# Cross-attention layers: PSUM banks shared in one ring for each reading engine, and the keys' high part subtracted on GpSimd

## The diff under test

The five banks for maxima, exponents and preparation, and `misc`, become two rings in the order in which they are used: three banks for all that VectorE reads (maxima, normalised tokens, queries, outputs, mask), four for all that ScalarE reads (exponents, preparation, placed maxima). The bank of the outputs stays by itself. TensorE waits, before it fills a bank, for the reader of the bank's last content, and small products wait by name for the product they build on. For contexts from the third on (18 pieces in all), ScalarE copies the key product a second time, whole, into `k_rest`, and GpSimd subtracts the high part there; before, VectorE did so from PSUM. ScalarE copies a prepared piece in its own slot, before in the slot behind it, and VectorE reads small products in the slot in which they are made.

```diff
-        max_ps = [bank(f"max_ps{r}") for r in range(3)]
-        exp_ps = [bank(f"exp_ps{r}") for r in range(2)]
-        o_ps, prep_ps, misc = bank("o_ps"), bank("prep_ps"), bank("misc")
+        dve_ps = [bank(f"dve_ps{r}") for r in range(3)]
+        act_ps = [bank(f"act_ps{r}") for r in range(4)]
+        o_ps = bank("o_ps")
+        first_ps = act_ps[3]
...
-            norm, normalized, xn, xn_copy, q, split = 5, 8, 15, 16, 17, 18
-        TURNED, DIVIDE, BACK, BACK_COPY, PRODUCT, ADD = 4, 5, 9, 10, 13, 14
+            norm, normalized, xn, q = 5, 8, 15, 17
+        TURNED, BACK, PRODUCT = 4, 9, 13
...
+        def dve_uses(b, s):
+            uses = [("max", n, i) for n, i in maxima_at(b, s)]
+            if b > lo:
+                uses += [(w, b - 1) for w, at in (("turned", TURNED), ("back", BACK), ("product", PRODUCT)) if s == at]
+            if asks(b):
+                uses += [(w, b + 2) for w, at in (("xn", Slots.xn), ("q", Slots.q)) if ask_slot(b, s) == at]
+            if turns_mask(b, s, MASK_TURN):
+                uses += [("mask", 0), ("mask", 1)]
+            return uses
+
+        def act_uses(b, s):
+            uses = [("exp", b, s)] if runs(b) else []
+            if prepared_at(b, s) is not None:
+                uses.append(("prep", b + 2, prepared_at(b, s)))
+            if placed_at(b, s):
+                uses.append(("place",) + placed_at(b, s))
+            return uses
...
                 def low(n):
                     for j, (c0, w) in enumerate(COLS):
+                        if n > 1:
+                            pool.wait_ge(xs.full_out, (n - 2) * 3 + j + 1)
+                            nc.gpsimd.tensor_tensor(k_rest[:, c0:c0 + w], k_rest[:, c0:c0 + w], k_parts[:, 0, c0:c0 + w],
+                                                    ALU.subtract).then_inc(xs.rest_out, 1)
                         pool.wait_ge(xs.mid_out, n * 3 + j + 1)
...
+                def act_bank_free(use):
+                    k = at_act[use] - len(act_ps)
+                    if k >= 0:
+                        what, n, i = act_ring[k]
+                        if what == "exp":
+                            pe.wait_ge(xs.exp_out, n * SLOTS + i + 1)
...
-                    after(pe, xs.max_out, n * MAXES + i - 2)
+                    dve_bank_free(("max", n, i))
...
-                    after(pe, xs.exp_out, n * SLOTS + i - 1)
-                    out = exp_ps[i % 2][0:k, 0:4 * S]
+                    act_bank_free(("exp", n, i))
+                    out = act_bank(("exp", n, i))[0:k, 0:4 * S]
...
                         ins = nc.scalar.copy(k_parts[:, 0, c0:c0 + w], bank[:, 0:w])
+                        if n > 1:
+                            ins.then_inc(xs.prep_out, 1)
+                            act.wait_ge(xs.low_out, n * 3)
+                            nc.scalar.copy(k_rest[:, c0:c0 + w], bank[:, 0:w]).then_inc(xs.full_out, 1)
+                            return
...
-                        if prepared_at(b, s - 1) is not None:
-                            prep(b + 2, prepared_at(b, s - 1))
+                        if prepared_at(b, s) is not None:
+                            prep(b + 2, prepared_at(b, s))
...
-                        if part_at(b, s - 2) is not None:
-                            k_less_high(b + 2, part_at(b, s - 2))
```

More of the change, by code:

```diff
@@ L262, in __init__ @@
         self.prep_out = sem("prep_out")
+        self.full_out = sem("full_out")
         self.rest_out = sem("rest_out")
@@ L391, with turn_mask, copy_mask @@
     WHOLE = 10
-    def turn_mask(self, nc, banks):
-        halves = [bank[:, :].bitcast(BF16) for bank in banks]
-        for ch in range(CH):
+    def turn_mask(self, nc, bank, part):
+        out = bank[:, :].bitcast(BF16)
+        for ch in range(*((0, self.WHOLE) if part == 0 else (self.WHOLE, CH))):
             k, at = chunk_keys(ch), ch % self.WHOLE
-            mm = nc.tensor.transpose(halves[ch // self.WHOLE][0:k, at * S:at * S + S], self.mask_q[:, ch * P:ch * P + k],
-                                     self.sh.ident_bf[0:S, 0:S])
-        return mm
[L402 to L406, removed]
+            mm = nc.tensor.transpose(out[0:k, at * S:at * S + S], self.mask_q[:, ch * P:ch * P + k], self.sh.ident_bf[0:S, 0:S])
+        return mm
+    def copy_mask(self, nc, bank, part):
+        turned = bank[:, :].bitcast(BF16)
+        if part == 0:
+            return nc.vector.tensor_copy(self.mask_k[:, 0:self.WHOLE, :].rearrange("k c q -> k (c q)"), turned[:, 0:self.WHOLE * S])
+        nc.vector.tensor_copy(self.mask_k[:, 10, :], turned[:, 0:S])
+        return nc.vector.tensor_copy(self.mask_k[0:LASTK, 11, :], turned[0:LASTK, S:2 * S])
     def load_ctx(self, sp, A, n):
@@ L474, in bank @@
             return c.enter_context(nc.psum_tensor(f"x{layer}_{name}", [P, 512], F32))
-        max_ps = [bank(f"max_ps{r}") for r in range(3)]
-        exp_ps = [bank(f"exp_ps{r}") for r in range(2)]
-        o_ps, prep_ps, misc = bank("o_ps"), bank("prep_ps"), bank("misc")
-        def prep_bank(n, m):
-            return (prep_ps, exp_ps[0], exp_ps[1])[m % 3] if n < 2 else prep_ps
-        misc_mm, misc_out = sem("misc_mm"), sem("misc_out")
+        dve_ps = [bank(f"dve_ps{r}") for r in range(3)]
+        act_ps = [bank(f"act_ps{r}") for r in range(4)]
+        o_ps = bank("o_ps")
+        first_ps = act_ps[3]
+        small_mm, small_out = sem("small_mm"), sem("small_out")
+        place_mm, place_out = sem("place_mm"), sem("place_out")
         once, bo_in, bo_scaled = sem("once"), sem("bo_in"), sem("bo_scaled")
-        ONCE = 2
         first = None if masked else First(nc, ctx, c, sh)
-        weight_banks = max_ps
+        weight_banks = dve_ps
         SPACED = (1, 4, 7, 10, 14, 22, 26, 30, 34)
         class Slots:
-            norm, normalized, xn, xn_copy, q, split = 5, 8, 15, 16, 17, 18
-        TURNED, DIVIDE, BACK, BACK_COPY, PRODUCT, ADD = 4, 5, 9, 10, 13, 14
[L502 to L512, removed]
+            norm, normalized, xn, q = 5, 8, 15, 17
+        TURNED, BACK, PRODUCT = 4, 9, 13
         def turns_mask(b, s, at):
             return layer == 0 and b == hi - 1 and s == at
-        MASK, MASK_TURN, MASK_COPY = HALF, HALF + 6, HALF + 8
+        MASK, MASK_TURN = HALF, HALF + 6
         MOE_NORM = HALF + 4
@@ L589, in of_slot, with act_bank, dve_bank, prep_bank @@
             return f, s // 2, 4 * f + 2 * (s % 2)
+        def dve_uses(b, s):
[14 more added lines that the diff above has]
+            return uses
+        slots = [(b, s) for b in range(lo - 1, hi) for s in turn_slots(b)]
+        act_ring = [use for b, s in slots for use in act_uses(b, s)]
+        dve_ring = [use for b, s in slots for use in dve_uses(b, s)]
+        dve_ring += [(w, hi - 1) for w in ("turned", "back", "product")]
+        first_uses = [] if masked else [("xn", lo), ("q", lo), ("xn", lo + 1), ("q", lo + 1)]
+        at_act = {use: k for k, use in enumerate(act_ring)}
+        at_dve = {use: k for k, use in enumerate(dve_ring)}
+        small_at = {use: k for k, use in enumerate(first_uses + [use for use in dve_ring if use[0] != "max"])}
+        place_at = {use: k for k, use in enumerate(use for use in act_ring if use[0] == "place")}
+        def act_bank(use):
+            return act_ps[at_act[use] % len(act_ps)]
+        def dve_bank(use):
+            return first_ps if use in first_uses else dve_ps[at_dve[use] % len(dve_ps)]
+        def prep_bank(n, m):
+            return act_ps[m % 3] if n < 2 else act_bank(("prep", n, m))
         with nc.Block() as block:
@@ L692, in prep @@
                             pe.wait_ge(xs.rest_out, n * 3 + m - 5)
-                    elif m <= 3 or m >= 7:
-                        pe.wait_ge(xs.prep_out, n * PREP + m)
-                    else:
-                        pe.wait_ge(xs.rest_out, n * 3 + m - 3)
+                    else:
+                        act_bank_free(("prep", n, m))
+                        if m == 3:
+                            pe.wait_ge(xs.prep_out, n * PREP + 3)
                     if m == 0:
@@ L711, in prep, with dve_bank_free, small_read @@
                     mm.then_inc(xs.prep_mm, 1)
-                def misc_free(use):
-                    after(pe, misc_out, at_misc[use])
+                def act_bank_free(use):
[4 more added lines that the diff above has]
+                            pe.wait_ge(xs.exp_out, n * SLOTS + i + 1)
+                        elif what == "place":
+                            pe.wait_ge(place_out, place_at[act_ring[k]] + 1)
+                        elif 3 <= i < 6:
+                            pe.wait_ge(xs.full_out, (n - 2) * 3 + i - 2)
+                        else:
+                            pe.wait_ge(xs.prep_out, n * PREP + i + 1)
+                    elif layer == 0:
+                        pe.wait_ge(xs.prep_out, 2 * PREP)
+                        pe.wait_ge(small_out, len(first_uses))
+                def dve_bank_free(use):
+                    if use in first_uses:
```

(85 more changed lines are left out.)

37 lines of the change are left out of this document (18 added, 19 removed).

## The computation

```python
def _L0_xattn_ref(x1, x2, wq, wk, wv, wo, bo):       # x1: layernorm(x), x2: ctx_1024
    q = (x1 @ wq.T).reshape(b, n, HEADS, HEAD_DIM).transpose(0, 2, 1, 3)
    k = (x2 @ wk.T).reshape(b, m, HEADS, HEAD_DIM).transpose(0, 2, 1, 3)
    v = (x2 @ wv.T).reshape(b, m, HEADS, HEAD_DIM).transpose(0, 2, 1, 3)
    dots = jnp.einsum('bhnd,bhmd->bhnm', q, k) * SCALE
    attn = jax.nn.softmax(dots, axis=-1)
    out = jnp.einsum('bhnm,bhmd->bhnd', attn, v)
    return out.transpose(0, 2, 1, 3).reshape(b, n, DIM) @ wo.T + bo
# _L1_xattn_ref: the same with a mask on the logits, and no bias

x = x + jnp.tanh(g_xattn[0]) * _L0_xattn_ref(_layernorm(x), ctx_1024, ...)
x = x + jnp.tanh(g_ffn[0]) * _L0_ffn_ref(_layernorm(x), ...)
x = x + jnp.tanh(g_xattn[1]) * _L1_xattn_ref(_layernorm(x), ctx_1024, ctx_1024, mask, ...)
x = x + jnp.tanh(g_ffn[1]) * _L1_ffn_ref(_layernorm(x), ...)
```

## Where the time went without the edit

| | us |
|---|---|
| median of 3 runs | 703.27 |
| lowest and highest of them | 701.34, 716.07 |
| the profiled execution, its own time | 700.54 |
| span of its slowest core (core 6) | 698.8 |
| spans of cores 0 to 3 | 685.8 to 687.1 |
| busy on core 6: TensorE matmul, VectorE, ScalarE, GpSimd | 626.6, 463.4, 397.4, 139.2 |

### One profiled run, no edit

The page is one execution under the profiler, slowest core; times in us unless marked ns, Lnnn a source line. Parts: engine busy times, 40 slices in busy tenths (PEclk is TensorE's granted clock), DMA queues, the critical chain, the costliest instruction groups (busy, mean ns, idle before and its releaser), DMA issues. The chain is left out here.

```text
span 698.8 us, 14509 instructions; the slowest of 8 cores (685.8 to 698.8 us)
## 1 busy us (share of the span) xinstructions
PE 626.6 (90%) x5141; PEld 379.7 (54%) x5141; DVE 463.4 (66%) x1366; ACT 397.4 (57%) x1016; POOL 139.2 (20%) x197
## 2 busy tenths in 40 slices
PE   5599999999998699999982899999999986998996
PEld 3335555555554366666650255565555543666776
DVE  4387777777786278888885977777787833554322
ACT  3315666666677457777760056666666663685541
POOL 3110101101001066776750001001000001800000
PEclk9766888888999989999995579999999997899999
DMA  5996081385632600000002021713700002500000
GB/s 139 187 211 145 23 192 49 86 176 114 171 81 65 128 1 1 2 1 2 1 2 70 0 70 22 176 22 79 169 1 2 1 2 82 161 1 2 1 1 13
DMA packets 32792, 46.39 MB, mean 66 GB/s; under 512 B 12350, under 2 KB 19654, under 8 KB 32720
## 3 DMA queue, kind: packets, MB, share of 16 engines
q1 hardware_dynamic: 30760, 44.67, 26.5%
q10 hardware_dynamic: 1960, 0.79, 0.7%
HBM read 34.74 MB, written 10.31 MB: 64 GB/s over the span
## 5 line engine op out<-in xcount | busy, mean ns | idle before, releaser
L904 ACT ACTIVATE x_probs<-x_exp_ps 128x400 f32<-128x400 f32 (+1 forms) x384 | 185.2, 506 | 105.8 <-PE x_exp_ps L764 99.5
L736 PE MATMUL x_max_ps<-x_k_st,x_q_st 96*100 96x512 bf16 (+1 forms) x384 | 163.5, 436 | 17.9 <-DMA x_q_st<-x_q_dram 12.5
L973 DVE CUSTOM_DVE_ANT_0 x_piece_masked<-x_max_ps,x_mask_q 100x512 bf16<-100x512 f32 (+1 forms) x192 | 118.8, 656 | 39.1 <-PE x_max_ps L736 36.2
L976 DVE TENSOR_REDUCE x_max_parts<-x_max_ps 100x1 f32<-100x512 f32 (+1 forms) x192 | 116.1, 653 | 38.7 <-PE x_max_ps L736 36.9
L764 PE MATMUL x_exp_ps<-x_q_st,x_k_st 102*128 102x200 bf16 (+1 forms) x768 | 135.1, 260 | 5.5 <-ACT x_probs L904 4.8
L764 PEld LDWEIGHTS x_exp_ps<-x_q_st,x_k_st 102*128 102x128 bf16 (+1 forms) x768 | 71.9, 102 | 66.8 <-ACT x_probs L904 20.5
L736 PEld LDWEIGHTS x_max_ps<-x_k_st,x_q_st 96*100 96x100 bf16 x384 | 51.2, 134 | 74.2 <-issue 26.4
L778 PE MATMUL x_o_ps<-x_probs,x_v 128*18 128x200 f32 x1536 | 88.3, 350 | 1.6 <-ACT x_probs L904 1.6
L760 PE MATMUL x_exp_ps<-x_mask_k,ident_bf 128*128 128x400 bf16 x192 | 65.5, 341 | 3.7 <-ACT x_probs L904 3.7
L648 POOL TENSOR_TENSOR x_k_parts<-x_k_rest,x_k_parts 128x512 bf16<-128x512 f32 (+1 forms) x24 | 26.3, 1103 | 163.6 <-ACT x_k_parts L889 163.6
L778 PEld LDWEIGHTS x_o_ps<-x_probs,x_v 128*18 128x18 f32 x1536 | 36.4, 99 | 29.7 <-issue 16.0
(11 more groups left out here) (257 smaller groups left out, 934.2 us busy)
## 6 DMA issues: line engine op xcount, KB each, us to landing
x_k_st<-x_k_dram SPq DMA_DIRECT2D x42, 361.0 KB, 8.1
x_k_dram<-x_k_parts SPq DMA_DIRECT2D x24, 361.0 KB, 5.4
x_ctx_raw<-in_ctx SPq DMA_DIRECT2D x8, 704.0 KB
x_k_st<-x_k_dram SPq DMA_DIRECT2D x12, 180.5 KB, 5.6
x_q_st<-x_q_dram SPq DMA_DIRECT2D x42, 50.0 KB, 2.4
moe_w<-in_L_ffn_w SPq DMA_DIRECT2D x1, 2048.0 KB, 10.7
x_q_dram<-x_q_par SPq DMA_DIRECT2D x7, 150.0 KB, 1.9
cell_Wq<-in_L_ffn_Wq SPq DMA_DIRECT2D x1, 384.0 KB
```

The lines of the kernel that those rows point to most:

```text
L736: nc.tensor.matmul(max_ps[i % 3][0:S, 0:w], q_st[r][0:SPLIT, h // 2, (h % 2) * S:(h % 2) * S + S], k_st[r][0:SPLIT, h // 2, c0:c0 + w], st ...
L904: nc.scalar.activation(probs[i % (2 * GROUP)][0:k, :], exp_ps[i % 2][0:k, 0:4 * S], ACT.Exp, scale=SCALE).then_inc(xs.exp_out, 1)
L973: nc.vector.tensor_tensor_reduce(piece_masked[:, i % 2, 0:w], piece, mask_q[:, c0:c0 + w], 1.0, LEAST, ALU.add, ALU.max, max_parts[:, h, j ...
L976: nc.vector.tensor_reduce(max_parts[:, h, j:j + 1], piece, AX_X, ALU.max).then_inc(xs.max_out, 1)
```

## A guess before measuring

TensorE was taken to set the pace in the cross layers. Its visible idle time of 5, 5 and 1.5 us, about 12 us, counted at two thirds as 8 us, gave 695 us, between 686 and 704.

## Measured

Run time went down by 2.6%.

| | before | after |
|---|---|---|
| median of 20 runs, us | 701.97 | 690.62 |
| lowest, us | 691.03 | 678.36 |
| span of core 0 in the profiled execution, us | 686.3 | 672.3 |
| busy on core 0 in layer 1's last turn: PE, PEld, us | 33.12, 17.97 | 32.01, 18.97 |

The ratio is 0.9736 (95% interval 0.9678 to 0.9794): faster. The medians stand at 0.984 and the lowest runs at 0.982, so by these three measures the change is worth 11 to 18 us. This is the firmest of the measures.

A forecast was written before the change was run, and what follows sets the result against it.

The forecast's parts named there:

- TensorE sets the pace, and only its waits for a free bank can be won: Cross layers: TensorE busy 35.32 of 37 us and 39.57 of 40; VectorE and ScalarE have room, so only bank waits pay.
- The waits are as large as the idle time of TensorE, some 12 us raw, of which two thirds come back: 8 us: Cross layers: visible TensorE idle time of about 12 us, part of it dependency, so 8 us gained.
- three stretches: Idle TensorE time: 1.68 of 37 us in layer 0, 2.45 of 23 in a layer's last turn, about 1% of layer 1.
- upper bound: Exponent products' weight loads: 20.5 us idle behind ScalarE's exponentials over the whole span, most under the matmul still running.
- ScalarE has room for 18 more copies, since it stays under TensorE: Stretch of 37 us: 18 copies of about 0.58 us, 10 us, raise ScalarE from 68% to some 73%, under TensorE.
- worst case of 710 us: Small products queue with maxima, copies delay exponentials near preparations: 0.5 us at some 30 places, half new; slower by over 2% 0.08.
- the likely case: Whole kernel: two thirds of about 12 us idle TensorE time won, 8 us, ending at 695 us; within 2% 0.70.
- Small products in VectorE's ring may delay the maxima: VectorE's ring of three: each small product waits in order with the maxima; part of the way to 710 us.

## Afterwards

### Why the prediction was right in its direction and too small in its size

The times in this part are the median span of all cores whose mean granted clock was at least 0.925 of full speed; before the change that is 687.5 us on one chip and 688.2 us on another. Four kernels differ only in the two causes (the lower left one ran on the second chip, and it happens to take as long as the kernel of before):

| | banks by purpose, two for the exponents | ring of four |
|---|---|---|
| ScalarE copies twice, GpSimd subtracts | 694.8 | 675.3 (the change) |
| VectorE subtracts from the bank | 687.45 | 669.9 |

The main cause of the gain is the left-to-right step, 17.6 to 19.5 us: TensorE may run more than two banks ahead of ScalarE's exponentials. With three banks for the exponents alone and nothing shared the kernel took 680.4 us, so the third bank by itself brings 14.4 of the 19.5 us; the ring's sharing and its fourth bank bring less (2.4 and 0.4 us in the turns that could be compared). ScalarE's second copy, with GpSimd's subtraction, costs 5.4 to 7.3 us. Together these are the 12 to 13 us measured.

**TensorE sets the pace, and only its waits for a free bank can be won.** Right. With ScalarE's banks divided by purpose again the whole gain was lost, and layer 1's last two turns, which prepare nothing, went from 39.9 and 33.2 us back to 41.5 and 36.7, exactly as before the change. Taking 18 subtractions off VectorE bought nothing.

**The waits are as large as the idle time of TensorE, some 12 us raw, of which two thirds come back: 8 us.** This is the step that failed: the term was mis-sized, 8 us where the rings brought 17.6 to 19.5. Two things were wrong with it. It took the gaps from three stretches and ended layer 0 at 213 us. Over all eight turns of core 0, the last of layer 0 ending at 223.8 us, the matmul column was idle for 16.8 us. And such gaps do not hold all of the waiting. With ScalarE's and VectorE's rings, but VectorE subtracting as before, the two layers of core 0 became 17.7 us shorter (349.3 to 331.6), while the idle time of the matmul column fell only from 16.8 to 10.1 us; the other 11 us had lain inside what the column calls busy. A matmul's record runs on for some 0.17 us behind the moment at which the next one could start: records of 0.33 and 0.34 us follow each other after 0.17 us (starts at 552.22 and 552.39 in layer 1's last turn). So a wait shorter than that leaves no gap, and a wait of 0.54 us ahead of a weight load left one of 0.31 us between matmuls.

The waits ahead of the weight loads did show the hidden part: 35.1 us for the exponents' banks before, 2.8 us after. The prediction read one of the two groups behind them, 20.5 us on the slowest core, and put it aside as an upper bound; the group of layer 1's mask products, 13.8 us, was left out. This sum is too large in its turn, since part of the wait moved to the products with the values (2.3 to 22.9 us). The Trainium skill, Perfetto Trace Analysis, Identifying the Most-Contended Engine, says that the share of time with a matmul busy is a poor measure of how close TensorE is to its limit, and names the share of time with weight loads among the better ones. The trace agrees: layer 1's third turn had matmuls busy for 41.07 of 41.50 us, 99%, and still became 1.6 us shorter, while its weight-load share was 53% and rose to 57%.

**ScalarE has room for 18 more copies, since it stays under TensorE.** Wrong, and hidden by the net result. ScalarE rose only to about 75% busy, yet the copies, with GpSimd's subtractions, cost 5.4 us with the ring and 7.3 us without; for those subtractions the trace shows nobody waiting. What counts is not ScalarE's share but its order: a copy of 0.59 us ahead of three exponentials starts them 0.48 us later, and TensorE stood 0.61 instead of 0.16 us for the last one. The prediction had named this risk, together with the next, in its worst case of 710 us, 7 us above the kernel of before. Of the two risks this one was real, and it alone cost about that much; the sum for the likely case carried nothing for it.

**Small products in VectorE's ring may delay the maxima.** No net loss came of it. With only VectorE's ring and the shifted slots left of the change, the kernel took 687.45 us, as before; layer 0's last three turns were 2.4 us longer and layer 1's first two 2.6 us shorter, and what caused either stays open. A fourth bank for VectorE instead of for ScalarE changed the time by less than 1 us.

So two steps missed in opposite directions: about 18 us where 8 were summed, and a cost of 5 to 7 where none was. That the measured median of 690.62 us lies near the foretold 695 us and inside the foretold range from 686 to 704 is luck in this sense: the kernel with the rings alone, without the cost that was left out, had a median of 683.85 us (four runs), outside it.

### What to carry to other kernels

Where one engine fills buffers and another drains them in order, measure the round trip of one buffer (start of the drain to the next start of a drain of the same buffer) and divide by the number of buffers: here 1.18 us over two banks is 0.59 us, above the 0.45 us of the drain. A third bank took nearly all of that loss away, and a fourth almost nothing (layer 1's last turn: 36.7, 33.6, 33.2 us). Read the gaps between TensorE's matmuls together with the waits before its weight loads: here the gaps that closed were 6.7 us, the waits before weight loads for these banks were 35.1 us, and 17.7 us came back, as part of the waiting moved elsewhere. Before moving work to an idle engine, look at what it adds to the queue of the engine that feeds it: 0.59 us on ScalarE, ahead of exponentials that TensorE waited for, to save 0.68 us on VectorE, which had room, was a loss. Share scarce buffers in the order of use: a shared ring of three (676.0 us) did better than three for the exponents and one for the rest (680.4 us), by 2.4 us in the turns compared.

### What was new about the hardware

GpSimd took 1.17 us for the subtraction of a 128x512 fp32 block (mean of 12) that VectorE did in 0.68 us from PSUM. Neither time changed when both engines ran at once: GpSimd's blocks took 1.17 us whether VectorE was busy for more or for less than half of the time, and VectorE's maxima of 100x512 blocks took 0.68 us in the 23 cases in which GpSimd worked beside them and in the 105 in which it did not. Four exponentials in one go took 1.69 us, 0.42 us each, two in one go 0.90, or 0.45, and a single one 0.50. Back to back they start 0.39 to 0.40 us apart while each record lasts 0.50 us, so short bursts cost ScalarE a few per cent of their own.
